# A graph network kernel: the one-hot of every fourth tile on ScalarE, the gates' arguments on GpSimd

### What is the reference?

```python
# layer 0, linear, so the sum over a node's edges may come ahead of the product
support = x @ weight
msgs = support[edge_col] * edge_val[:, None]
out = jax.ops.segment_sum(msgs, edge_row, num_segments=N_NODES) + b
# layer 1
edge_proj = edge_attr @ W_sum + b_sum
sum3d = jax.ops.segment_sum(edge_proj, src, num_segments=num_nodes)
cent_term = jax.nn.sigmoid(centralities @ W_cent + b_cent)     # (nodes, 1) @ (1, 256)
vor_term = jax.nn.sigmoid(voronoi_values @ W_vor + b_vor)
return x + z_in[in_deg] + z_out[out_deg] + cent_term + vor_term + sum3d
```

### Which lines change?

ScalarE makes the one-hot of tiles 3, 7, 11, ...: it subtracts the block's base from the edges' sources (128x1), squares the distance to each column (128x128), and takes Relu(1 - square) (128x128). VectorE skips these tiles. TensorE waits on the semaphore of the engine that made the tile. ScalarE's node steps come 5 positions later in its list. The gates' arguments become two multiplications of 256 columns and one addition of 512 on GpSimd, with weights and biases broadcast to all 128 partitions; the node values are read with one value per descriptor, as two loads of 48 x 128 values and two short ones, and the count of loads that TensorE, ScalarE, VectorE and GpSimd wait for at the start goes from 14 to 16.

```diff
+    OWN, ACT_LEAD = 4, 5
...
-        gate = sb(ctx, "gate", [3, 2 * D])
-        vecs = sb(ctx, "node_vecs", [3, NODES_PAD])
-        vec = sb(ctx, "node_vec", [3, P])
+        gate = sb(ctx, "gate", [P, 2 * D])
+        gate_b = sb(ctx, "gate_b", [P, 2 * D])
+        gate_in = sb(ctx, "gate_in", [P, 2 * D])
+        vecs = sb(ctx, "node_vecs", [P, BLOCKS, 2])
+        vec = sb(ctx, "node_vec", [P, 2])
...
-        LOADS = 14
+        LOADS = 16
...
-                    sp.wait_ge(S["consts"], 6)
+                    sp.wait_ge(S["ones"], 1)
                     for n, (w, b) in enumerate((("L1_gnn_W_cent", "L1_gnn_b_cent"), ("L1_gnn_W_vor", "L1_gnn_b_vor"))):
-                        sp.dma_start(gate[n:n + 1, n * D:(n + 1) * D], A[w]).then_inc(S["loaded"], 16)
-                        sp.dma_start(gate[2:3, n * D:(n + 1) * D], line(b)).then_inc(S["loaded"], 16)
+                        sp.dma_start(gate[:, n * D:(n + 1) * D], A[w].broadcast_to([P, D])).then_inc(S["loaded"], 16)
+                        sp.dma_start(gate_b[:, n * D:(n + 1) * D], line(b).broadcast_to([P, D])).then_inc(S["loaded"], 16)
+                    whole = (BLOCKS - 1) * P
                     for n, name in enumerate(("node_vec1_n2", "node_vec1")):
-                        sp.dma_start(vecs[n:n + 1, 0:NODES], A[name].rearrange("t o -> o t")).then_inc(S["loaded"], 16)
+                        sp.dma_start(vecs[:, 0:BLOCKS - 1, n], A[name][0:whole, :].rearrange("(b p) o -> p (b o)", p=P),
+                                     allow_slow_non_contiguous=True).then_inc(S["loaded"], 16)
+                        sp.dma_start(vecs[0:LAST_ROWS, BLOCKS - 1, n:n + 1], A[name][whole:NODES, :]).then_inc(S["loaded"], 16)
...
+                def gate_arguments(q, k, first):
+                    own_wait(gp, S["vec_in"], q + 1)
+                    if first:
+                        own_wait(gp, S["loaded"], 16 * LOADS)
+                    else:
+                        own_wait(gp, S["gates_ready"], q)
+                    for n in range(2):
+                        nc.gpsimd.tensor_scalar(gate_in[:, n * D:(n + 1) * D], gate[:, n * D:(n + 1) * D], vec[:, n:n + 1], None,
+                                                ALU.mult).then_inc(S["gates_scaled"], 1)
+                    own_wait(gp, S["gates_scaled"], q * 2 + 2)
+                    nc.gpsimd.tensor_tensor(gate_in[:], gate_in[:], gate_b[:], ALU.add).then_inc(S["gates_in"], 1)
+
+                nc.gpsimd.memset(vecs[:], 0.0).then_inc(S["ones"], 1)
...
+                                 (Z, gather_z), (GATE, gate_arguments), (STAGE, bias_x)])
...
-                    pe.wait_ge(hot_ready, i + 1)
+                    pe.wait_ge(*((act_hot_ready, i // OWN + 1) if k % OWN == OWN - 1 else (hot_ready, i - i // OWN + 1)))
...
-                def gate_arguments(q, k, first):
-                    pe.wait_ge(S["vec_in"], q + 1)
-                    if not first:
-                        pe.wait_ge(S["gates_ready"], q)
-                    nc.tensor.matmul(p_g, vec[:], gate[:], start=True, stop=True).then_inc(S["gates_in"], 1)
...
+                    nc.scalar.activation(vec[:], at(vecs, b), ACT.Copy).then_inc(S["vec_in"], 1)
...
-                    nc.scalar.activation(sig[:], p_g, ACT.Sigmoid).then_inc(S["gates_ready"], 1)
+                    nc.scalar.activation(sig[:], gate_in[:], ACT.Sigmoid).then_inc(S["gates_ready"], 1)
...
+                def hots(i, k, opening, g):
+                    if k % OWN < OWN - 1:
+                        return
+                    if i < OWN:
+                        ac.wait_ge(based, 1)
+                    ac.wait_ge(rec_in[k % R], turn_of(k, g) * 16 + 16)
+                    nc.scalar.activation(related_src[:], pbase[:, bass.ds(i, 1)], ACT.Identity, scale=-1.0,
+                                         bias=rec[:, k % R, SRC:SRC + 1]).then_inc(related, 1)
+                    ac.wait_ge(related, i // OWN + 1)
+                    nc.scalar.activation(far[:], c["iota"][:], ACT.Square, bias=related_src[:], scale=-1.0).then_inc(far_ready, 1)
+                    if not opening or k >= H:
+                        ac.wait_ge(summed, i - H + 1)
+                    ac.wait_ge(far_ready, i // OWN + 1)
+                    nc.scalar.activation(hot[:, k % H, :], far[:], ACT.Relu, bias=c["ones"][:, 0:1], scale=-1.0
+                                         ).then_inc(act_hot_ready, 1)
+
+                once = {17 + ACT_LEAD + 4 * n: [copy_weights(n)] for n in range(2 * DC)}
+                once[17 + ACT_LEAD + 8 * DC] = [copy_product]
+                woven(ac, (0, hots), once=once,
+                      nodes=[(ACT_LEAD + p, step) for p, step in (
+                          (COPY_H, copy_h2), (NORM2, norm_x2), (NORM1, norm_x1), (ROOT2, deviate(1)), (ROOT1, deviate(0)),
+                          (SIG, gates), (COPY, copy_turned), (STAGE, stage))])
...
                 def hots(i, k, opening, g):
+                    if k % OWN == OWN - 1:
+                        return
                     ve.wait_ge(rec_in[k % R], turn_of(k, g) * 16 + 16)
```

More of the change, by code:

```diff
@@ L1049, in sources_and_layers_0_1 @@
         hot = sb(ctx, "s_hot", [P, H, P])
+        related_src = sb(ctx, "s_related", [P, 1])
+        far = sb(ctx, "s_far", [P, P])
         b0 = sb(ctx, "s_b0", [P, D])
@@ L1092, in sources_and_layers_0_1 @@
         rec_in = [sem(f"s_rec_in{k}") for k in range(R)]
-        hot_ready = sem("s_hot_ready")
+        hot_ready, act_hot_ready, related, far_ready = (sem("s_" + n) for n in ("hot_ready", "act_hot_ready", "related", "far_ready"))
         summed, block_added = sem("s_summed"), sem("s_added")
         names = ("loaded", "consts", "ones", "w_turned", "w_copied", "bq_ready", "staged", "vec_in", "indeg_in", "deg_min", "deg_ready",
-                 "turned", "copied", "times_w", "edge_sums", "gates_in", "gates_ready", "x1_ready", "edge_terms", "z_added1",
+                 "turned", "copied", "times_w", "edge_sums", "gates_in", "gates_scaled", "gates_ready", "x1_ready", "edge_terms", "z_added1",
                  "z_added", "gate_added1", "terms_ready", "h1_ready", "h1_added", "x2_ready", "h2_ready", "h2_turned",
@@ L1225, in add_gate @@
                     return step
-                nc.gpsimd.memset(vecs[:], 1.0).then_inc(S["ones"], 1)
+                def gate_arguments(q, k, first):
[10 more added lines that the diff above has]
+                nc.gpsimd.memset(vecs[:], 0.0).then_inc(S["ones"], 1)
                 woven(gp, nodes=[(DVE_LEAD + G2, add_gate(1, "gate_added1", "terms_ready")), (DVE_LEAD + G1, add_gate(0, "z_added", "gate_added1")),
                                  (DVE_LEAD + Z2, add_z(1, "z_added1", "z_added")), (DVE_LEAD + Z1, add_z(0, "edge_terms", "z_added1")),
-                                 (Z, gather_z), (STAGE, bias_x)])
+                                 (Z, gather_z), (GATE, gate_arguments), (STAGE, bias_x)])
             @block.tensor
@@ L1316, in _ @@
                 woven(pe, (0, sum_rows), once=once,
-                      nodes=[(TIMES_W, times_w), (ATTR, attributes), (GATE, gate_arguments), (TURN, turn_sums),
+                      nodes=[(TIMES_W, times_w), (ATTR, attributes), (TURN, turn_sums),
                              (QK, h2_times_qk), (TURN_H, turn_h2)])
@@ L1350, in stage @@
                         ac.wait_ge(S["loaded"], 16 * LOADS)
-                        ac.wait_ge(S["consts"], 6)
-                    nc.scalar.activation(vec[:], vecs[:, bass.ds(b * P, P)], ACT.Copy).then_inc(S["vec_in"], 1)
+                        ac.wait_ge(S["consts"], 4)
+                    nc.scalar.activation(vec[:], at(vecs, b), ACT.Copy).then_inc(S["vec_in"], 1)
                     nc.scalar.activation(deg[:, 0:1], indeg[:, bass.ds(b, 1)], ACT.Copy).then_inc(S["indeg_in"], 1)
@@ L1402, in _ @@
                 nc.vector.memset(blk[:], 0).then_inc(S["consts"], 1)
-                nc.vector.memset(gate[:], 0.0).then_inc(S["consts"], 1)
                 nc.vector.memset(eps[:], EPS).then_inc(S["consts"], 1)
@@ L1408, in _ @@
                 nc.vector.tensor_scalar(pbase[:], blk_all[:], float(P), None, ALU.mult).then_inc(based, 1)
-                ve.wait_ge(S["ones"], 1)
-                nc.vector.memset(vecs[:, NODES:NODES_PAD], 0.0).then_inc(S["consts"], 1)
                 nc.vector.memset(acc[:], 0.0).then_inc(cleared, 1)
```

### Where does the old version spend its time?

One profiled execution on the slowest core, in us unless ns is written; L12 is line 12 of the kernel. 1 busy time (PEld: TensorE's weight loads), 2 busy tenths in 40 slices (PEclk: granted clock), 3 DMA queues, 4 the chain that ended last, 5 costly groups with the idle time before them and its releaser, 6 DMA issues. The chain is left out here.

```text
span 4471.2 us, 84875 instructions
## 1 busy us (share of the span) xinstructions
PE 3856.6 (86%) x17905; PEld 2771.2 (62%) x17905; DVE 3616.0 (81%) x11293; ACT 1928.3 (43%) x5871; POOL 2873.9 (64%) x3320
## 2 busy tenths in 40 slices
PE   2887779877599999979999999998995888888887
PEld 2766568766255555538888888887993445455544
DVE  9877989832799999978888888886776677777775
ACT  4533334333044444438888888885661111111111
POOL 2777767777133333337777777774777777777775
PEclk9999989998799999989999999999997899999998
DMA  5666666666688888855555555554223344434343
GB/s 183 206 203 208 208 164 215 210 208 204 189 248 255 255 255 252 252 166 155 159 158 158 157 159 158 158 158 116 86 79 109 113 116 117 116 116 116 116 118 96
DMA packets 477816, 750.54 MB, mean 168 GB/s; under 512 B 72268, under 2 KB 355050, under 8 KB 477103
## 3 DMA queue, kind: packets, MB, share of 16 engines
q0 software_dynamic: 135312, 387.89, 28.1%
q1 hardware_dynamic: 342032, 357.48, 27.7%
HBM read 555.77 MB, written 195.73 MB: 168 GB/s over the span
## 5 line engine op out<-in xcount | busy, mean ns | idle before, releaser
L1607 POOL DMA_INDIRECT a_row<-h_rows,a_idx x832 | 794.1, 954 | 267.3 <-issue 207.6
L2214 POOL DMA_INDIRECT r_row<-h_rows,r_idx x832 | 799.0, 960 | 254.0 <-issue 145.9
L787 POOL DMA_INDIRECT src_records<-rec,posT x784 | 760.2, 970 | 310.7 <-issue 161.6
L974 PE MATMUL p_h<-X,hotT 128*128 x3136 | 782.4, 402 | 149.3 <-ACT rec L897 95.8
L974 PEld LDWEIGHTS p_h<-X,hotT 128*128 128x128 f32 x3136 | 607.7, 200 | 259.8 <-issue 178.7
L2255 PE MATMUL r_p_s<-r_row,r_hot 128*128 128x272 f32 x1664 | 563.4, 439 | 187.2 <-DVE r_row L2391 117.7
L1240 PE MATMUL s_sums<-s_rec,s_hot 128*128 128x385 f32 x1664 | 647.6, 516 | 62.3 <-DVE s_hot L1426 59.3
L1690 PE MATMUL a_p_q<-nodes,a_hotT 128*128 x1664 | 571.2, 425 | 52.9 <-issue 47.5
L2255 PEld LDWEIGHTS r_p_s<-r_row,r_hot 128*128 128x128 f32 x1664 | 296.1, 201 | 482.6 <-DVE r_row L2391 296.5
L2399 DVE TENSOR_TENSOR sums<-sums,r_p_s 128x272 f32 x832 | 359.5, 432 | 263.9 <-PE r_p_s L2255 256.3
L897 ACT ACTIVATE rec<-p_h,wgtT 128x256 f32<-128x256 f32 x784 | 359.1, 472 | 430.4 <-PE p_h L974 423.8
(11 more groups left out here) (339 smaller groups left out, 6747.1 us busy)
## 6 DMA issues: line engine op xcount, KB each, us to landing
s_rec<-src_records SPq DMA_DIRECT2D x832, 193.0 KB, 3.4
a_locs<-dloc_rows SPq DMA_DIRECT2D x208, 256.0 KB
rec<-in_edge_attr SPq DMA_DIRECT2D x91, 512.0 KB, 4.6
a_row<-h_rows,a_idx POOLq DMA_INDIRECT x832, 4.0
r_row<-h_rows,r_idx POOLq DMA_INDIRECT x832
src_records<-rec,posT POOLq DMA_INDIRECT x784
xin<-x_rows SPq DMA_DIRECT2D x49, 128.0 KB, 2.8
x_rows<-xv SPq DMA_DIRECT2D x49, 128.0 KB
```

The source lines that it names most:

```text
L787: gp.indirect_dma_start(out=src_records, out_offset=bass.IndirectOffsetOnAxis(ap=posT[:, n:n + 1], axis=0), in_=rec[:, g % NB * GROUP + n ...
L974: last = nc.tensor.matmul(p_h[n % HB], hotT[:, q % HR, b, i * P:(i + 1) * P], rows[:, b, :], start=b == 0, stop=b == 1)
L1607: gp.indirect_dma_start(out=row[:, k, 0:D], out_offset=None, in_=env["h2_rows"], in_offset=bass.IndirectOffsetOnAxis(ap=idx[:, k:k + 1], a ...
L2214: gp.indirect_dma_start(out=row[:, k % R, 0:D], out_offset=None, in_=env["h3_rows"], in_offset=bass.IndirectOffsetOnAxis(ap=idx[:, k:k + 1 ...
```

### How fast was the old version?

| | value |
|---|---|
| time, median of 3 runs | 4477.82 us (4475.57 to 4481.68) |
| the profiled execution: time, span | 4473.21 us, 4471.2 us |
| TensorE, VectorE, ScalarE, GpSimd busy over the span | 86%, 81%, 43%, 64% |
| the stage of the change: TensorE products L1240, first to last start | 1161.9 to 1967.4 us |
| ScalarE busy from 1500 to 1600 us | 41.99 us |
| GpSimd busy from 1500 to 1600 us | 34.04 us |
| DMA engines' share from 1500 to 1600 us | 0.85, at 250 GB/s |

### What was expected?

It took TensorE and VectorE, both nearly full, to bound the stage together. About 50 us gained over 49 blocks, less 25 us for loads at the start, gave 25 us less: 4453 us, range 4412 to 4486 us.

### What happened to the run time?

Change in run time: -0.42%.

The changed kernel takes 4457.55 us (median of 5 runs, 4452.23 to 4467.48) against 4477.82 us; the ratio is 0.9958, with a 95% interval from 0.9945 to 0.9971. The stage of the change accounts for nearly all of it: from the first to the last start of its product with the one-hots it now takes 1160.1 to 1946.4 us, 786.3 us, against 805.5 us before (1161.9 to 1967.4).

What follows compares the result with a forecast made beforehand.

Steps and rivals of the forecast that it cites:

- The change relieves both engines, and relieving only one would leave the other as the limit: Stage of the change: TensorE (98.80 of 100 us busy) and VectorE (97.91) run in step, both nearly full; both get relief.
- 1.0 us per block, 50 us in all: Stage of the change: VectorE loses four one-hots, 1.46 us per block, keeps 1.0 to 1.1; over 49 blocks about 50 us less.
- GpSimd gives back 0.4 us per block: VectorE's one-hots slow from 0.34 to 0.46 us beside GpSimd's additions; gate arguments, estimated at 3 us, return about 0.4 us.
- The single-value loads cost 25 us: Kernel start: 12,288 single values at an assumed 40 ns on 16 DMA engines take some 30 us; TensorE waits, 25 us subtracted.
- ScalarE runs ahead and few waits come of it: ScalarE gains four one-hots of roughly 1.1 us per block; 8 buffers let it run ahead, so few waits were expected.
- The DMA share: Stage of the change: the share rises from 0.85 to about 0.91 and does not yet bind.

### Why was the prediction right, and where its terms were wrong?

The kernel was forecast at 4453 us and took 4457.55 us. The direction, the engine and the place of the gain were right. That the number came so close is luck: two terms were wrong by much, the gain in the stage (50 us forecast, about 27 us read from the traces) and the cost at the start (25 us forecast, 8 us read), and their errors cancelled.

**The main cause of the outcome is VectorE's relief from the one-hots.** With ScalarE's one-hots alone, and the gates' product left on TensorE, the kernel took 4465.65 us, 0.9961 of the time before; the whole change takes 0.9958. With the gates' move alone it took 4497.41 us, 1.0032 of the time before. So VectorE set the pace of this stage, and TensorE did not, although both were busy for over 97 us of 100.

**"The change relieves both engines, and relieving only one would leave the other as the limit": wrong.** The step took two full engines for two limits. TensorE's busy time is modelled. With its product kept it ran on to 99.16 of 100 us, while VectorE waited for it only 2.9 us in 600; with its product gone and all one-hots on VectorE, a block became 0.20 us longer. Its idle time by releaser was the better guide: before the change VectorE's additions waited 2.1 us in 600 for TensorE.

**"1.0 us per block, 50 us in all": about half of it, 0.55 us per block.** The direction and the place were right; the size failed in two steps. First, a one-hot was priced at its duration, 364 ns. Neighbouring instructions overlap, and from its start to the next one's it takes 0.29 to 0.31 us, so that four are worth 1.17 us and not 1.46. Second, the prediction counted on VectorE staying as full as it was and put new waits at nothing. Every one-hot stood between two additions into the same block's sums and covered the second one's wait for the first. With the one-hot gone and nothing in its place, an addition starts 0.776 us after the one before it, and an addition and a one-hot took 0.77 us together before (0.463 + 0.308): this one of a block's four one-hots brings nothing. Counted from start to next start, the additions' time rose by 0.31 us per block and the node steps' by 0.27 us. Of the latter, 0.22 us lies at one node step of 0.20 us, which a reading of 8 block numbers (598 ns) follows: with a one-hot ahead of it, it took 0.30 us to the next start in the mean, and now it takes 0.52 us.

That the addition's wait gives gain back is shown: a kernel in which every fourth addition went to a spare buffer and needed no wait, and which leaves these sums out of the nodes, was 22.8 us faster than the same kernel with the wait. The spare buffer also lies at a fixed place, where the other additions take their block's place from a register; no run separates the two, but the profile names the addition ahead as what ended the idle time. That the reading gives its part back is read from the trace only: when the reading was moved, the node step fell from 0.52 to 0.30 us, but the time came out beside the one-hots instead.

**"GpSimd gives back 0.4 us per block": mis-sized, in the right direction.** With the gates' move alone the block became 0.20 us longer and the mean one-hot went from 364 to 385 ns. In the changed kernel the overlapped one-hots lose 0.30 us per block, against 0.40 us before, although GpSimd does more. The prediction priced the gates' arguments as if all of them were additions. Of their 3.3 us per block 2.03 us are multiplications, and the 37 one-hots of the changed kernel (1300 to 1900 us) that lie beside a multiplication alone took 0.38 us in the mean, with 0.26 us to the next start, which is what a one-hot beside nothing takes (in other runs 0.03 to 0.06 us more). Beside GpSimd's additions it is otherwise: a one-hot next to no GpSimd operation takes 0.34 us, single ones beside an addition 0.7 us and more, and all 58 that took over 0.39 us beside one addition alone ended 0.07 to 0.10 us after that addition did. So it is mainly the additions that cost, and how they fall on the one-hots: with the gates' move alone the gates' addition lay alone beside 20 one-hots in 38 blocks, which took 0.57 us in the mean, and in the changed kernel beside 7 in 40 blocks, which took 0.35 us. The Trainium skill, page "SBUF — State Buffer", section "SBUF: two separate sides", says that VectorE and GpSimd share one pair of ports, which a GpSimd instruction, or a VectorE instruction in a two-port mode or with two SBUF inputs, holds for its whole length while the other blocks. The trace agrees with that beside additions, with a one-hot that began at 1511.25 and took 0.71 us, to 0.09 us after the end of a GpSimd addition of 0.72 us that began at 1511.15; beside multiplications it shows no such hold, since all 37 one-hots ended before the multiplication did. The page draws no such line between GpSimd's operations; the measurement decides. In which mode the one-hot runs no run here shows.

**"The single-value loads cost 25 us": 8 us.** TensorE's wait for the node values grew from 2.39 to 10.13 us; over all kernels it was 2.39 and 4.9 us with the old loads and 10.1 to 12.3 us with the new ones, so the cost lies between 5 and 10 us. The 12,288 values were in place 11 us after the first was issued (1173.35 to 1184.31 us); if they spread evenly over 16 engines, that is at most 14 ns for each (an estimate), where 40 ns had been assumed with no row to price it.

**"ScalarE runs ahead and few waits come of it": right.** TensorE waited 0.3 us in the whole stage for ScalarE's one-hots. The DMA share went to 0.89 from 1500 to 1600 us, close to the 0.91 forecast. The sum, then: 0.55 us times the forecast's 49 blocks is 27 us (the 832 tiles make 52 rounds of 16, which would be 29 us), less 8 us at the start, 19 to 21 us; the stage measured 19.2 us less.

### What carries over to other kernels?

Price an instruction that is taken off a full engine by the time from its start to the next start, and look at what will then stand side by side: an instruction between two dependent ones is worth nothing if the dependent one has to wait as long. When work is taken from one engine, choose the items so that dependent operations stay apart, or give neighbours separate accumulators. Two engines at 98% need not be two limits; the idle time by releaser says which one waits for the other, and undoing one half of a change says which half brought the gain.

### What was not expected of the hardware?

VectorE's wait for its own result: two dependent additions of 385 columns (0.55 us each) start 0.776 us apart with a semaphore between them, and 0.472 us apart where the second needs nothing of the first. The Trainium skill, page "VectorE: DVE Perf Modes", section "The DRAIN you can't avoid", says of a measured chain of 8 copies that a semaphore after each costs nothing extra there. These additions differ from that, by 0.30 us for each such pair.

The reading of 8 words from SBUF into VectorE's registers took 598 ns from offsets that were multiples of 16 bytes and 1849 ns from offsets 8 bytes further, where the reading also came 2 positions later. When it came 3 positions later and the table was moved with it, so that the offsets stayed, it took 599 ns again. That the offset makes the difference is therefore likely and not shown alone, and what in the chip or in the instruction does it was not tried.
